# Transformer experts: the place of two layer normalisations among VectorE's work of a tile

### Which function is being tuned?

```python
def _layernorm(x, g, b):
    m = x.mean(-1, keepdims=True)
    v = ((x - m) ** 2).mean(-1, keepdims=True)
    return (x - m) * jax.lax.rsqrt(v + 1e-05) * g + b

def _expert(x, Wqkv, bqkv, Wo, bo, g1, be1, W1, bf1, W2, bf2, g2, be2):
    ...
    attn = jax.nn.softmax(jnp.einsum('bhqd,bhkd->bhqk', q * scale, k), axis=-1)
    ctx = jnp.einsum('bhqk,bhkd->bhqd', attn, v).transpose(0, 2, 1, 3).reshape(b, s, d)
    ctx = ctx @ Wo.T + bo
    x = _layernorm(x + ctx, g1, be1)
    h = jax.nn.gelu(x @ W1.T + bf1, approximate=False)
    h = jax.nn.gelu(h @ W2.T + bf2, approximate=False)
    return _layernorm(x + h, g2, be2)
```

### Which lines change?

Only the order of VectorE's work in the loop changes; no instruction is added or removed. In head 2, `middle_stats` of tile i-1 (add, bn_stats, bn_aggr) comes after the two copies of the head and before its row maximum; it stood at the end of head 1, ahead of those copies. `end_stats` of tile i-2 comes after head 6's row maximum; it stood at the end of head 5. `inverse(i, 1)` comes ahead of `end_norm` and `add_second`; it stood behind both.

```diff
@@ -2563,15 +2563,14 @@
                     if i < tiles:
                         keep_turned(i, hd, 0)
                         keep_turned(i, hd, 1)
-                        if HEADS * i + hd + AHEAD < heads:
-                            row_max(HEADS * i + hd + AHEAD)
+                    if hd == 2 and 0 < i <= tiles:
+                        middle_stats(i - 1)
+                    if HEADS * i + hd + AHEAD < heads:
+                        row_max(HEADS * i + hd + AHEAD)
                     if hd == 0 and 0 < i <= tiles:
                         context(i - 1, 1)
-                    if hd == 1:
-                        if i + 1 < tiles:
-                            scale_bias(i + 1)
-                        if 0 < i <= tiles:
-                            middle_stats(i - 1)
+                    if hd == 1 and i + 1 < tiles:
+                        scale_bias(i + 1)
                     if hd == 2:
                         if 0 < i <= tiles:
                             middle_norm(i - 1)
@@ -2579,15 +2578,15 @@
                         inverse(i, 0)
                     if hd == 4 and i < tiles:
                         context(i, 0)
-                    if hd == 5 and i >= 2:
-                        end_stats(i - 2)
                     if hd == 6:
+                        if i >= 2:
+                            end_stats(i - 2)
+                        if i < tiles:
+                            inverse(i, 1)
                         if i >= 2:
                             end_norm(i - 2)
                         if 0 < i <= tiles:
                             add_second(i - 1)
-                        if i < tiles:
-                            inverse(i, 1)
             back.mix(dve, spare + ring)
```

### What did one profiled run look like?

The page is one execution under the profiler, slowest core; times in us unless marked ns, Lnnn a source line. Parts: engine busy times, 40 slices in busy tenths (PEclk is TensorE's granted clock), DMA queues, the critical chain, the costliest instruction groups (busy, mean ns, idle before and its releaser), DMA issues. The chain is left out here.

```text
span 3069.0 us, 52763 instructions
## 1 busy us (share of the span) xinstructions
PE 2453.9 (80%) x18627; PEld 2037.6 (66%) x18627; DVE 1550.3 (51%) x3095; ACT 1154.3 (38%) x2240; POOL 521.4 (17%) x818
## 2 busy tenths in 40 slices
PE   6979689769977849975785999999999989964256
PEld 4858579769965744764784777777777777754244
DVE  3636522232235751143444777777777767742355
ACT  2333212111212321121223666666666656624433
POOL 0000022122212110510001222222222212110043
PEclk8989789869978969977997999999999999976578
DMA  5000022124332120320665231234254452112223
GB/s 127 1 7 1 19 87 84 65 90 133 107 80 73 55 90 35 118 71 22 226 258 175 72 110 38 75 110 128 68 142 135 113 143 67 26 50 48 83 67 106
DMA packets 133799, 268.82 MB, mean 88 GB/s; under 512 B 33378, under 2 KB 70280, under 8 KB 130468
## 3 DMA queue, kind: packets, MB, share of 16 engines
q1 hardware_dynamic: 114740, 212.77, 22.3%
q0 software_dynamic: 18800, 52.69, 6.5%
HBM read 461.01 MB, written 65.74 MB: 172 GB/s over the span
## 5 line engine op out<-in xcount | busy, mean ns | idle before, releaser
L2239 PE MATMUL tx_ring<-g_ident,tx_p 128*128 128x128 f32 x2552 | 401.4, 284 | 53.9 <-DVE tx_p_t L2484 20.4
L2239 PEld LDWEIGHTS tx_ring<-g_ident,tx_p 128*128 128x128 f32 x2552 | 286.8, 142 | 165.4 <-DVE tx_p_t L2484 57.1
L2477 DVE TENSOR_REDUCE tx_neg_max<-tx_scores 128x1 f32<-128x1354 f32 x232 | 361.0, 1556 | 16.2 <-PE tx_scores L2227 16.1
L2373 ACT ACTIVATE tx_p<-tx_scores,tx_neg_max 128x1354 f32<-128x1354 f32 x232 | 322.3, 1389 | 88.2 <-DVE tx_neg_max L2477 85.5
L2484 DVE COPY tx_p_t<-tx_ring 128x512 f32<-128x512 f32 x464 | 301.2, 679 | 46.4 <-PE tx_ring L2239 46.3
L2380 ACT ACTIVATE tx_p_t<-tx_ring 128x384 f32<-128x384 f32 x232 | 113.1, 488 | 272.9 <-PE tx_ring L2239 269.3
L2227 PE MATMUL tx_scores<-tx_keys,tx_queries 96*128 96x512 f32 (+1 forms) x696 | 202.8, 400 | 15.6 <-DMA tx_queries<-tx_q_hi 11.2
L2279 PE MATMUL tx_ring<-tx_p_t,tx_values 128*32 128x128 f32 x5104 | 152.0, 274 | 18.3 <-ACT tx_p_t L2380 17.8
L2279 PEld LDWEIGHTS tx_ring<-tx_p_t,tx_values 128*32 128x32 f32 x5104 | 135.9, 110 | 29.4 <-ACT tx_p_t L2380 28.9
L2227 PEld LDWEIGHTS tx_scores<-tx_keys,tx_queries 96*128 96x128 f32 x696 | 115.9, 193 | 27.0 <-issue 16.5
L192 PE MATMUL ln_turned<-g_ident,g_xn 128*128 128x128 f32 x176 | 38.6, 402 | 117.3 <-DVE g_xn L179 117.3
(11 more groups left out here) (958 smaller groups left out, 5281.4 us busy)
## 6 DMA issues: line engine op xcount, KB each, us to landing
tx_keys<-expert_keys SPq DMA_DIRECT2D x696, 169.5 KB
lv1e_w<-in_L_ffn_W SPq DMA_DIRECT2D x232, 256.0 KB
tx_w<-in_L_ffn_W SPq DMA_DIRECT2D x58, 1024.0 KB
lv0e_w<-in_L_ffn_W SPq DMA_DIRECT2D x200, 256.0 KB
tx_values<-expert_values SPq DMA_DIRECT2D x58, 704.0 KB
tx_rows<-in_L_ffn_rows SPq DMA_DIRECT2D x29, 640.0 KB, 3.9
g_adj_t<-in_adj_t POOLq DMA_DIRECT2D x3, 3872.0 KB, 22.9
expert_values<-kv_v SPq DMA_DIRECT2D x8, 1408.0 KB, 5.7
```

Of the source, the lines that this page charges most:

```text
L2239: last = nc.tensor.transpose(ring[u % 2][:, (t - t0) * P:(t - t0 + 1) * P], p[n % 2][:, t * P:(t + 1) * P], g.ident[:])
L2373: nc.scalar.activation(p[n % 2][:, 0:N], sc[n % 2][:, 0:N], ACT.Exp, bias=neg_max[:, n % 4:n % 4 + 1], accum_out=row_sum[:, i % 2, hd:hd + ...
L2477: nc.vector.tensor_reduce(neg_max[:, n % 4:n % 4 + 1], sc[n % 2][:, 0:N], AX_X, ALU.max, negate=True)\
```

### How fast was the old version?

| | before |
|---|---|
| median of 3 runs | 3071.9 us (3063.94 to 3073.24) |
| profiled execution, its own time | 3070.76 us |
| its span in the profile | 3069.0 us |
| mean granted TensorE clock | 0.899 of full speed |
| PE / DVE / ACT / POOL busy, whole span | 80% / 51% / 38% / 17% |
| transformer loop in the trace | about 1638 to 2720 us |

### Did it help?

Run time stayed within half a per cent, down by 0.46%.

| | before | after |
|---|---|---|
| median | 3072.28 us (7 runs, 3063.94 to 3075.33) | 3057.55 us (7 runs, 3054.25 to 3061.87) |
| ratio to before | | 0.9954, 95% interval 0.9943 to 0.9964 |
| span of the profiled execution | 3069.0 us | 3055.8 us |
| PE / DVE / ACT / POOL busy | 80% / 51% / 38% / 17% | 80% / 51% / 38% / 17% |

The kernel is 14.7 us faster by the medians; the ratio makes it 14.1 us, with an interval from 11 to 17.5.

A forecast was written before the change was run, and what follows sets the result against it. The limit passes between engines: TensorE's ring waits for VectorE's copies, ScalarE for the row maximum. 0.25 and 0.15 us sum to 0.4 us a tile, over 28 tiles 11 us: 3061 us, 8 in 10 between 3051 and 3073.

The forecast's parts named there:

- Head 6 to 7: Between add_second and head 7's copies: moving the inverse out starts the copies earlier; 0.25 of 0.5 us a tile kept.
- The wait for GpSimd: Before add_second: end scaling must wait for GpSimd (2.07 us from the statistics' start), ending near 2038.1, past 2038.01.
- The end statistics in head 5: End of head 5: the statistics held nothing up there; c1 of head 6 waited 0.52 us for TensorE after them.
- Head 2: Head 2's copies: no 0.72 us tx_x wait, TensorE some 0.4 us ahead, VectorE's later wait shortened: 0.15 us.
- The way to slower: End scaling stalls behind GpSimd, costing 0.4 us a tile, and head 2's exponential is delayed: 3083 us; slower 0.07.

### Why was the prediction right, and one term too small?

The forecast was 3061 us, 11 us less than before, in a range of 3051 to 3073; measured were 3057.55 us, 14.7 us less. (The 11 us were counted from the 3071.9 us that were known then.) The main cause: two pieces of VectorE's work left places where TensorE's ring of two banks, and behind it the row maximum and the exponential, waited for them. In a tile of 36.55 us the inverse of the row sums, moved from behind the addition of the second product into the wait in front of it, saves 0.34 us, of which the end scaling's wait for GpSimd takes 0.08 us back; the first normalisation's statistics, moved behind head 2's copies, save 0.26 us. That is 0.53 us a tile in the trace (36.55 to 36.02 us), 14.8 us over 28 tiles. With only the first normalisation's statistics moved the kernel took 6.7 us less, with only the work of heads 5 and 6 moved 8.6 us less.

**Head 6 to 7: forecast 0.25 us a tile, measured 0.27.** The step said that the inverse of the row sums, which stood between the addition and head 7's copies out of the ring (c0, then c1), fits into the 2.02 us in which VectorE waited for the second feed-forward product. With only the inverse moved the kernel took 10.1 us less, and head 7's part of the tile shrank by 0.35 us. With the whole change the copies begin 0.36 us after the addition, not 0.96. Not all of the 0.6 us is a gain: the second copy now waits 0.12 us for TensorE to turn c1, and head 7's row maximum comes 0.38 us sooner behind the addition (1.78 us, 2.16 before). The forecast named TensorE's c1 but took half of the 0.5 us without a sum, so that its 0.25 us meets the 0.27 is partly luck: what was gained is 0.35 us, and 0.08 us is lost again to the wait for GpSimd.

**The wait for GpSimd: right.** It was forecast that the end normalisation's scaling could start 2.07 us after its statistics and would end just past the old start of the addition. It starts 2.17 us after them (1992.84 to 1995.01 us), VectorE having idled 0.73 us, and the addition starts 0.08 us late. The forecast's terms (2033.51 + 0.69 + 1.56 + 2.07 + 0.4) add up to 2038.23 us, where it wrote 2038.1; on the same scale the scaling ended at 2038.17 us (4.66 us behind the start of head 6's c1 copy). With the end statistics left in head 5, and the rest of the change made, the wait is gone, a tile takes 35.95 us and the kernel 17.8 us less than before. That this is better than the whole change, by 0.07 us a tile, is read from the traces; the intervals of the two times overlap.

**The end statistics in head 5: right that they held nothing up, but not settled to the last microsecond.** Moved alone they change a tile by 0.04 us, 1.1 us in all, where the runs showed 5.2 us less (interval 2 to 8). The regular tiles do not hold the other 4 us. Single executions differ by such amounts. In the profiled execution of the kernel before, heads 1 to 4 of one tile late in the loop take 20.68 us instead of 16.05; the same tile is long, by 3.7 to 7.4 us, in the kernel after, with only the inverse moved, and with the first normalisation's statistics behind the row maximum. It is as short as the others in the remaining four, this one among them. Eight single executions do not say whether that is chance or belongs to the order.

**Head 2: the mechanism right, the term mis-sized, 0.15 us forecast and 0.26 measured.** The step said that VectorE's run starts at the same time whether it waits for ScalarE's tx_x or for TensorE's c0, that TensorE gets ahead by some 0.4 us, and that this saves VectorE its later wait of 0.23 us, of which 0.15 were kept. The run does start at the same time (4.13 us behind head 0's context, 4.11 before), and VectorE did gain 0.20 us: the row maximum in head 3 starts 9.42 us behind head 0's context, 9.62 before. But TensorE's lead was larger: the query projection (L2258), which waits for head 2's copies, starts 5.57 us behind that context and started 6.44 us behind it, 0.87 us less. 0.39 us of it are left at the end of head 3's c2 (the group of three blocks that ScalarE copies), since c2 waits for VectorE's first copy of head 3, which is 0.13 us later than before. And what was left out is ScalarE. It copies c2 of head 3 and then the turned rows of the first normalisation (L2421), for which TensorE's next turn waits. Before, from the timeline:

```profile
2015.83 1.16 PE L2258 MATMUL tx_ring<-tx_xg_t,tx_wq 128*128 128x128 f32 x8
...
2018.81 0.21 ACT L2373 ACTIVATION_READ_ACCUMULATOR tx_p<-tx_scores,tx_neg_max 128x1 f32 x1
...
2019.34 0.49 ACT L2380 ACTIVATE tx_p_t<-tx_ring 128x384 f32<-128x384 f32 x1 [0.32 <-PE tx_ring L2239]
...
2019.72 0.80 ACT L2421 ACTIVATE tx_x_t<-tx_ring,tx_cols 128x128 f32<-128x128 f32 x2
...
2020.58 0.42 PEld L2239 LDWEIGHTS tx_ring<-g_ident,tx_p 128*128 128x128 f32 x4 [0.28 <-ACT tx_x_t L2421]
```

and after:

```profile
2012.64 0.19 ACT L2373 ACTIVATION_READ_ACCUMULATOR tx_p<-tx_scores,tx_neg_max 128x1 f32 x1
...
2012.87 0.49 ACT L2380 ACTIVATE tx_p_t<-tx_ring 128x384 f32<-128x384 f32 x1
...
2013.36 0.81 ACT L2421 ACTIVATE tx_x_t<-tx_ring,tx_cols 128x128 f32<-128x128 f32 x2
...
2014.22 0.42 PEld L2239 LDWEIGHTS tx_ring<-g_ident,tx_p 128*128 128x128 f32 x4 [0.39 <-ACT tx_x_t L2421]
```

Behind head 0's context (2009.39 and 2003.32 us) L2380 starts after 9.95 us before and 9.55 us after, without its wait of 0.32 us, and L2421 after 10.33 and 10.04 us. TensorE's turn behind it comes after 11.19 and 10.90 us. So the lead of TensorE, which the forecast saw, is worth 0.29 us through ScalarE, more than through VectorE, and head 4's product with the values and its context come 0.26 us sooner.

**The way to slower: not taken, but near.** It was said that in heads 6 and 7 the wait for GpSimd could drag the ring, and that statistics ahead of head 2's row maximum would delay the exponential: 3083 us. The first did happen, at 0.08 us a tile and not the 0.4 feared. In head 2 the row maximum itself covers GpSimd: it needs about 1 us and has 1.55. With the first normalisation's statistics alone moved, and one place further, behind the row maximum, VectorE idled 1.00 us ahead of the scaling and the kernel took 32.5 us more than before. The exponential behind head 2's row maximum was not delayed: it starts 8.03 us behind head 0's context (2011.35 us), and started 8.15 us behind it before (2017.54 us), when ScalarE was still copying the queries.

### What carries over to other kernels?

Where three engines pass two banks around, follow each of them through the stretch, not only the one that is moved: what ends the wait of the third engine may be worth more than the wait of the first. Move small work into a wait that the trace shows in front of a result (here 2.02 us before the second product), and out of the place between that result and the next read of the ring. When a small step on another engine lies between two of the pieces, keep an operation longer than that step between them: 1.55 us of row maximum hid about 1 us of GpSimd; with nothing in that place, heads 1 to 4 took 1.13 us longer.

### What did the runs show of the hardware that was not expected?

VectorE's copy of the inverse (128x128) takes 0.23 to 0.25 us where GpSimd does not work on rows of 256 beside it, 0.49 us in head 6 before, beside GpSimd's addition of the residual, and 0.77 us with the end statistics left in head 5 and the rest of the change made, beside its multiplication. In this last case it starts 0.04 us after GpSimd's instruction and ends 0.08 us after it (2351.29 + 0.77 against 2351.25 + 0.73 us). The Trainium skill's page "SBUF — State Buffer", in "Who interferes with whom", states that a VectorE copy can use the port pair that it shares with GpSimd, and that the one that comes first holds the pair for its whole instruction. The order of the two and the late end agree with that; that only 0.08 us remained after GpSimd's end, where a copy alone takes 0.23 us, says that not all of the copy was held back. The copies out of the ring, which read PSUM, were not seen to lengthen beside GpSimd: all 464 of the kernel after take 0.68 to 0.69 us.

The tile with the long stretch (20.68 us in heads 1 to 4, against 16.05) has an idle time of TensorE of 3.17 us that the trace puts down to "issue", that is, to nothing that it shows. This view of the kernel before cuts its time at the idle stretch; the columns are the length, busy time of PE, PEld, DVE, ACT and POOL, the granted clock, and the DMA share with its rate:

```profile
2486.00:2490.00 4.00, 1.20 (x8) 0.94 (x8) 2.84 (x4) 0.00 (x0) 0.00 (x0) 0.94 0.94 218
2490.00:2496.00 6.00, 5.48 (x19) 4.50 (x19) 1.67 (x5) 2.56 (x5) 0.46 (x2) 0.50 0.22 58
```

Behind the idle time the granted clock was 0.50, the lower of its two levels (1.2 GHz), in the 6 us shown, where the loop as a whole shows 1.00. So the stall cost about 4.6 us in that tile, more than its own length. What held TensorE is not shown. The DMA engines were busy for 94% of that stretch, but load alone is not enough: with only the first normalisation's statistics moved they were as busy in the same place (1.00 over 10 us) and TensorE did not stop.
